# A graph transformer layer pair with LayerNorm: the input's second use read from a turned copy in DRAM, added by DMA

### Which function is being tuned?

```python
def hgt_layer(x, ntype, src, dst, etype, Wk, Wq, Wv, Wa, pri, Watt, Wmsg, skip):
    k, q, v = typed_linear(x, ntype, Wk), typed_linear(x, ntype, Wq), typed_linear(x, ntype, Wv)   # (n, H, HD)
    k_e, q_e, v_e = k[src], q[dst], v[src]
    # kw, mv: k_e @ Watt[:, etype], v_e @ Wmsg[:, etype], head by head
    a = jnp.sum(kw * q_e, axis=-1) * pri.T[etype] / SQRT_D
    ea = jnp.exp(a - segment_max(a, dst)[dst])
    attn = ea / segment_sum(ea, dst)[dst]
    h = segment_sum((mv * attn[:, :, None]).reshape(-1, H * HD), dst)
    h = typed_linear(h, ntype, Wa)
    alpha = sigmoid(skip)[ntype][:, None]
    return h * alpha + x * (1.0 - alpha)

h = x
for l in range(2):
    h = hgt_layer(h, ...)
out = _layernorm(x + h)
```

### What was edited?

The copy of x that the last stage adds is no longer loaded in rows. In layer 0, SyncE stores each turned group of 512 nodes of `x_t` to DRAM (`x_cols`), and VectorE's scaling of a block waits for it. In layer 1, just ahead of the gathers of the last chunk, GpSimd issues two DMAs, each over half of the columns, that read `x_cols` and add it to `x_t` in SBUF (`accum_op=ALU.add`); GpSimd waits for them at the end of the edge stage. The last stage loses its three loads and one of the five matmuls of every tile.

```diff
--- before.py
+++ after.py
@@ -131,6 +131,7 @@
     table = nc.dram_tensor("kv_table", [NPAD * ET, ROW], F32).ap()
     queries = nc.dram_tensor("queries", [NPAD, D], F32).ap()
     tile_ends = nc.dram_tensor("tile_ends", [2, NG * P], I32).ap()
+    x_cols = nc.dram_tensor("x_cols", [P, N], F32).ap()
     places = nc.dram_tensor("places", [TILES, TE], BF16).ap()
     edge_masks = nc.dram_tensor("edge_masks", [TILES, M_W], BF16).ap()
     tile_masks = nc.dram_tensor("tile_masks", [NCH, R_W], F32).ap()
@@ -162,13 +163,12 @@
 
         node_sems = {n: sem(n) for n in (
             "w_in", "bd_zero", "bd_scaled", "masked", "tables_kv", "kvq_done", "kv_sb", "q_sb", "tables_mm", "evac_act",
-            "evac_dve", "query_out", "acc_zero", "wa_in", "neg_exp", "gates", "wa_scaled", "x_scaled", "cols_masked", "mixed", "x_new")}
+            "evac_dve", "query_out", "acc_zero", "wa_in", "neg_exp", "gates", "wa_scaled", "x_scaled", "cols_kept", "cols_masked", "mixed", "x_new")}
         node_sems["table_out"] = [sem(f"table_out_{i}") for i in range(2)]
         edge_sems = edge_semaphores(sem)
         out_sems = {n: node_sems[n] for n in ("cols_masked",)}
         out_sems |= {n: sem(n) for n in (
             "last_mask", "rows_done", "aggr", "stats", "eps", "root", "inverse", "shifts", "normed")}
-        out_sems["x_rows"] = [sem(f"x_rows_{i}") for i in range(2)]
         out_sems["stored"] = [sem(f"stored_{i}") for i in range(2)]
         for l in range(L):
             with ExitStack() as first:
@@ -177,9 +177,9 @@
                     prep = Prepare(nc, lambda n, shape, dt: sb(n, shape, dt, first), sem, banks, x, src, dst, etype, ntype, x_t, acc,
                                    ntype_b, edge_ix, windows, ident, ramp, tile_sel, head_sel, head_rep, head_exp, head_sum, lane,
                                    tile_ends, places, edge_masks, tile_masks)
-                tables(nc, l, node_sems, banks, x_t, acc, ntype_b, Wk, Wq, Wv, pri, Watt, Wmsg, Wa, skip, w_h, rest, table, queries, prep)
+                tables(nc, l, node_sems, banks, x_t, acc, ntype_b, Wk, Wq, Wv, pri, Watt, Wmsg, Wa, skip, w_h, rest, table, queries, prep, x_cols)
             edges(nc, l, edge_sems, banks, acc, edge_ix, windows, ident, ramp, tile_sel, head_sel,
-                  head_rep, head_exp, head_sum, lane, table, queries, places, edge_masks, tile_masks, x_t, ntype_b, rest, Wq)
+                  head_rep, head_exp, head_sum, lane, table, queries, places, edge_masks, tile_masks, x_t, ntype_b, rest, Wq, x_cols)
             if l == L - 1:
                 node_rows(nc, out_sems, banks, x_t, acc, ntype_b, ident, w_h, x, out)
 
@@ -451,7 +451,7 @@
             last.then_inc(self.put, 1)
 
 
-def tables(nc, l, s, banks, x_t, acc, ntype_b, Wk, Wq, Wv, pri, Watt, Wmsg, Wa, skip, w_h, rest, table, queries, prep):
+def tables(nc, l, s, banks, x_t, acc, ntype_b, Wk, Wq, Wv, pri, Watt, Wmsg, Wa, skip, w_h, rest, table, queries, prep, x_cols):
 
     with ExitStack() as ctx:
         def sb(name, shape, dt=F32):
@@ -515,12 +515,21 @@
                             sp.wait_ge(s["q_sb"], (l * QB + b + 1))
                             sp.dma_start(queries[bass.ds(b * NB, NB), :].rearrange("(i p) f -> p i f", p=P), q_rows[:, :, :]).then_inc(s["query_out"], 16)
 
+                def keep(g):
+                    n0, n1 = g * 512, min(N, (g + 1) * 512)
+                    sp.wait_ge(prep.put, TURN_AT["x", g] + 1)
+                    sp.dma_start(x_cols[:, n0:n1], x_t[:, n0:n1]).then_inc(s["cols_kept"], 16)
+
                 if prep:
+                    keep(0)
                     prep.load_x(sp, 1)
                     prep.load_ntype(sp, 1)
                     for b in range(NBLK):
                         prep.sp_block(sp, b)
+                        if b % 2 == 0 and b // 2 + 1 < NT_GROUPS:
+                            keep(b // 2 + 1)
                         store(b, b < QB)
+                    sp.wait_ge(s["cols_kept"], 16 * NT_GROUPS)
                     sp.wait_ge(prep.masks_out, 80)
                     sp.wait_ge(prep.windows_in, 16)
                 else:
@@ -583,6 +592,8 @@
 
                     x_b = x_t[:, b * NB:(b + 1) * NB]
                     dve.wait_ge(s["masked"], (blocks(b) + 1) * NT)
+                    if prep:
+                        dve.wait_ge(s["cols_kept"], 16 * (b // 2 + 1))
                     if b == 0:
                         dve.wait_ge(s["gates"], 3 * (l + 1))
                     v.tensor_scalar(x_b, masked[b % 2][:, 0, :], rest[:, 0:1], None, ALU.mult).then_inc(s["x_scaled"], 1)
@@ -791,7 +802,7 @@
 def edge_semaphores(sem):
     one = ["indexed", "onehot_dist", "onehot", "spread_dist", "spread_made", "q_spread", "q_spread_sb", "keys_t", "products",
            "scores", "messages",
-           "summed", "added", "stat_steps", "pe_steps", "act_steps", "carry_init", "late_wq", "late_masked", "late_scaled", "late_mm", "late_sb"]
+           "summed", "added", "stat_steps", "pe_steps", "act_steps", "carry_init", "late_wq", "late_masked", "late_scaled", "late_mm", "late_sb", "x_added"]
     s = {n: sem(n) for n in one}
     for n in ("masks_in", "places_in", "late_out"):
         s[n] = [sem(f"{n}_{p}") for p in range(2)]
@@ -801,7 +812,7 @@
 
 
 def edges(nc, l, s, banks, acc, edge_ix, windows, ident, ramp, tile_sel, head_sel, head_rep, head_exp,
-          head_sum, lane, table, queries, places, edge_masks, tile_masks, x_t, ntype_b, rest, Wq):
+          head_sum, lane, table, queries, places, edge_masks, tile_masks, x_t, ntype_b, rest, Wq, x_cols):
 
     with ExitStack() as ctx:
         def sb(name, shape, dt=F32):
@@ -913,6 +924,9 @@
                         for i in range(2):
                             pool.wait_ge(s["late_out"][i], 16 * ((late_before(NBLK) + 1 - (i + QB) % 2) // 2))
                     pool.nop(nofuse=True)
+                    if l == L - 1 and isinstance(ch.turn, int) and ch.c == NCH - 1:
+                        for n0, n1 in ((0, N // 2), (N // 2, N)):
+                            pool.dma_start(x_t[:, n0:n1], x_cols[:, n0:n1], accum_op=ALU.add, max_dma_last_dim=4096).then_inc(s["x_added"], 16)
                     for q in range(NQ):
                         if isinstance(ch.turn, int) and ch.c == NCH - 1 and q == NQ - 1:
                             continue
@@ -924,6 +938,8 @@
                                                     bass.IndirectOffsetOnAxis(ap=ix[ch.tri][:, j:j + 1], axis=0)).then_inc(s["rows_in"][ch.tri][q], 16)
 
                 over_chunks(pool, l, body)
+                if l == L - 1:
+                    pool.wait_ge(s["x_added"], 32)
 
             @block.scalar
             def _(act):
@@ -1328,7 +1344,6 @@
             return ctx.enter_context(nc.sbuf_tensor(f"last_{name}", shape, dt))
 
         masked = [sb(f"masked{i}", [P, NT, GN]) for i in range(2)]
-        rows = sb("x_rows", [P, XT, D])
         eps = sb("eps", [P, 1])
         stats = [sb(f"stats{i}", [P, GT, 6]) for i in range(2)]
         mv = [sb(f"mv{i}", [P, GT, 2]) for i in range(2)]
@@ -1352,9 +1367,6 @@
             @block.sync
             def _(sp):
                 full = XT - 1
-                for i, (t0, t1) in enumerate(((0, GT * 2), (GT * 2, full))):
-                    sp.dma_start(rows[:, t0:t1, :], x[t0 * P:t1 * P, :].rearrange("(t p) f -> p t f", p=P)).then_inc(s["x_rows"][i], 16)
-                sp.dma_start(rows[0:XR, full, :], x[full * P:N, :]).then_inc(s["x_rows"][1], 16)
                 for g in range(groups):
                     sp.wait_ge(s["normed"], tiles_before(g + 1))
                     if g < groups - 1:
@@ -1437,11 +1449,9 @@
                 for g in range(groups):
                     if g >= 4:
                         pe.wait_ge(s["normed"], tiles_before(g - 3))
-                    pe.wait_ge(s["x_rows"][0 if g < 2 else 1], 16 if g < 2 else 32)
                     for k, (tile, n) in enumerate(tiles(g)):
                         to = row_ps[g % 4][0:n, k * D:(k + 1) * D]
-                        t_.matmul(to, ident[0:n, 0:n], rows[0:n, tile, :], start=True, stop=False)
-                        t_.matmul(to, x_t[:, tile * P:tile * P + n], ident[:, :], start=False, stop=False)
+                        t_.matmul(to, x_t[:, tile * P:tile * P + n], ident[:, :], start=True, stop=False)
                         for t in range(NT):
                             if k == 0 and t < NT - 1:
                                 pe.wait_ge(s["cols_masked"], masks_before + g * (NT - 1) + t + 1)
```

### What did one profiled run look like?

How to read it: one execution, slowest core, us unless ns; L and a number is a source line. 1 busy time by engine, 2 the same in 40 slices (tenths; PEclk the granted TensorE clock), 3 DMA queues, 4 the chain that set the end, 5 groups by cost and what they waited for, 6 DMA issues and landing times. The chain is left out here.

```text
span 4585.4 us, 126477 instructions
## 1 busy us (share of the span) xinstructions
PE 3738.6 (82%) x28362; PEld 3380.0 (74%) x28362; DVE 3523.3 (77%) x12416; ACT 3171.4 (69%) x7476; POOL 3121.9 (68%) x3300
## 2 busy tenths in 40 slices
PE   8787877877887888888798888887888878888887
PEld 6677777777777777777677777777777777777777
DVE  6677777777777777777777777777777777777787
ACT  3377777777777777777534777777777777777774
POOL 0277777777777777777304777777777777777773
PEclk9899999999999999999899999999999999899998
DMA  8776666666666666666367666666666666666662
GB/s 274 256 208 189 197 198 194 194 197 194 194 201 200 194 191 197 190 198 198 112 242 228 194 192 199 198 198 192 196 197 190 197 198 192 195 196 193 196 199 65
DMA packets 743322, 897.60 MB, mean 196 GB/s; under 512 B 120594, under 2 KB 598608, under 8 KB 742353
## 3 DMA queue, kind: packets, MB, share of 16 engines
q0 software_dynamic: 154752, 422.78, 32.6%
q1 hardware_dynamic: 576561, 459.69, 32.5%
q10 hardware_dynamic: 11040, 4.56, 0.4%
HBM read 795.21 MB, written 91.36 MB: 193 GB/s over the span
## 5 line engine op out<-in xcount | busy, mean ns | idle before, releaser
L923 POOL DMA_INDIRECT edge_kv<-kv_table,edge_ix x3224 | 3068.1, 952 | 1055.9 <-issue 915.9
L1065 PE MATMUL bank<-edge_onehot,edge_msg 128*128 128x128 f32 x6464 | 947.1, 300 | 197.3 <-DVE edge_msg L1178 194.1
L1187 DVE TENSOR_TENSOR acc<-acc,bank 128x128 f32 x3232 | 919.8, 285 | 205.0 <-PE bank L1070 76.4
L950 ACT ACTIVATE edge_dist<-ramp,edge_ix 128x128 bf16<-128x128 f32 x3232 | 1021.0, 388 | 0.0
L1065 PEld LDWEIGHTS bank<-edge_onehot,edge_msg 128*128 128x128 f32 x6464 | 849.9, 209 | 226.1 <-DVE acc L1187 105.7
L1034 PE MATMUL bank<-edge_spread,edge_qw 128*128 128x128 f32 x6464 | 912.5, 287 | 7.2 <-ACT edge_spread L964 5.8
L1052 PE MATMUL bank<-edge_prod,head_sum 128*128 128x128 f32 x6464 | 911.7, 292 | 0.3
L976 ACT ACTIVATE edge_qe<-bank 128x512 f32<-128x512 f32 x808 | 475.6, 589 | 597.2 <-PE bank L1034 583.0
L1034 PEld LDWEIGHTS bank<-edge_spread,edge_qw 128*128 128x128 f32 x6464 | 825.3, 200 | 25.6 <-ACT edge_spread L964 6.9
L1052 PEld LDWEIGHTS bank<-edge_prod,head_sum 128*128 128x128 f32 x6464 | 816.1, 202 | 17.9 <-DVE edge_prod L1171 0.7
L1044 PE MATMUL bank<-ident,edge_kv 128*128 128x128 f32 x3232 | 520.8, 286 | 229.6 <-DMA edge_kv<-kv_table,edge_ix 228.6
(11 more groups left out here) (152 smaller groups left out, 3454.3 us busy)
## 6 DMA issues: line engine op xcount, KB each, us to landing
edge_qw<-queries SPq DMA_DIRECT2D x3232, 64.0 KB
edge_pl<-places SPq DMA_DIRECT2D x202, 512.0 KB
kv_table<-tab_rows SPq DMA_DIRECT2D x100, 768.0 KB, 3.4
edge_kv<-kv_table,edge_ix POOLq DMA_INDIRECT x3224
edge_em<-edge_masks SPq DMA_DIRECT2D x202, 192.5 KB
queries<-edge_kv ACTq DMA_DIRECT2D x34, 128.0 KB, 2.5
edge_tm<-tile_masks SPq DMA_DIRECT2D x202, 4.0 KB
acc<-in_x SPq DMA_DIRECT2D x6, 512.0 KB, 5.7
```

The lines of the kernel that those rows point to most:

```text
L923: pool.indirect_dma_start(kv[ch.tri][:, j, :], None, table[:, :], bass.IndirectOffsetOnAxis(ap=ix[ch.tri][:, j:j + 1], axis=0)).then_inc(s ...
L950: last = a.activation(dist[q % 2][:, k, :], ramp[:, :], ACT.Abs, bias=rel[:, j:j + 1], scale=-1.0)
L1065: last = t_.matmul(ag_ps[q % 2][:, k * TE:(k + 1) * TE], msg[:, q * QT + k, :], onehot[ch.par][:, q * QT + k, :], start=True, stop=True)
L1187: v.tensor_tensor(acc[:, bass.ds(at[j], TE)], acc[:, bass.ds(at[j], TE)], ag_ps[q % 2][:, k * TE:(k + 1) * TE], ALU.add).then_inc(s["added ...
```

### How fast was the old version?

| | before |
|---|---|
| median time | 4589.82 us (4589.75 to 4593.08, 3 runs) |
| profiled execution | 4587.13 us, span 4585.4 us, granted clock 0.929 |
| busy share of the span | PE 82%, DVE 77%, ACT 69%, POOL 68% |
| DMA | 897.60 MB, mean 196 GB/s; software queue 32.6% of 16 engines' span, the larger hardware queue 32.5% |

### Did it help?

Change in run time: +0.18%.

The changed kernel takes 4598.17 us (median of 15 runs, 4594.9 to 4604.22) against 4589.96 us (15 runs on the same chips): a ratio of 1.0018, 95% interval 1.0011 to 1.0025, or 8 us slower. The profiled execution has a span of 4594.6 us against 4585.4, 9.2 us more.

| | before | after | difference |
|---|---|---|---|
| last table store of layer 0 issued | 187.5 | 192.7 | +5.2 |
| from the gather ahead of the last chunk's 12 to the start of the last stage | 4459.39 to 4517.87: 58.5 | 4465.01 to 4537.33: 72.3 | +13.8 |
| last stage, from its first GpSimd mask to the end | 67.5 | 57.3 | -10.2 |

The account below looks back on a forecast made before the run. The prediction took TensorE to bound the last stage before and VectorE after, with late gathers delaying the edge stage's end. It summed -9 + 10 + 6 = +7 us on 4589.8 to 4597 us, range 4582 to 4615.

Parts of the forecast that it names:

- the middle term: End of the edge stage: the last gathers land 5 to 25 us later, some 5 us absorbed, +10 us.
- The DMAs hold up the gathers: End of the edge stage: turning of keys waits for gathers, so gathers coming later behind the accumulating DMAs delay the end.
- Their price, 5 to 25 us of delay with 5 us absorbed, +10: End of the edge stage: last gathers land 5 to 25 us later, some 5 us of that absorbed, +10 us.
- An add may take twice a copy: Accumulating DMAs: 3.2 MB at 276 GB/s take 11.6 us; an add reading both sides may take twice that.
- It is their place in the queue ahead of the gathers: End of the edge stage: both accumulating DMAs are issued from the same queue ahead of the last 12 gathers.
- Layer 0, +6: Layer 0: 3.2 MB of stores join a stage already waiting for table stores; half of 11.6 us, +6 us.
- The last stage, VectorE takes over, -9: Last stage: TensorE saves 10.9 us plus up to 4.3, but VectorE's about 48 us becomes the bound, so only -9 us.
- The 44 us that were left for TensorE: Last stage: some 44 us of TensorE work remain after the change, against about 48 us for VectorE.
- The faster outcome that was named: DMAs share engines without holding up gathers, layer 0 hides its stores: 4580 us; faster by over 0.2% given 0.14.

### Why was the prediction right, and where its steps missed?

The prediction was the sum of three terms, -9 us in the last stage, +10 at the end of the edge stage and +6 in layer 0, so +7 us and 4597; the kernel took 4598.17 against 4589.96, +8.2 us. That the sum came this near is in part luck: the middle term was 3.8 us too small, and the last stage gained 1.2 us more than was said, for a reason that held only in part. The main cause of the slowdown is the place of the two accumulating DMAs: issued ahead of the last 12 gathers, in the same queue, they hold these back until the last of their own 3.2 MB is moved, and TensorE waits 13.8 us for the rows. With the same DMAs issued behind the last gather the kernel takes 0.9990 of the time before in place of 1.0018, 13 us less.

1. *The DMAs hold up the gathers.* Right. From the last gather ahead of the final 12 to the start of the last stage it took 58.5 us before, 72.3 with the DMAs ahead of the gathers, 57.8 without them and 58.9 with them behind.

2. *Their price, 5 to 25 us of delay with 5 us absorbed, +10.* The mechanism was right and this term too small: it measured +13.8. The step that missed is the slack. The rows of the last chunk's first four gathers landed 14.6 us later than in the kernel without the DMAs, inside the 5 to 25 us, and the stretch to the end of the stage was 14.5 us longer than there. The gathers already arrived just in time before (17.2 us of waits for them in 90 us), so a late one is paid almost fully. When the transfers were made shorter by 7.9 us, by plain copies in place of adds, the wait shrank by 7.8.

3. *An add may take twice a copy.* Right. The adds went in 1280 packets of 2500 bytes, 0.222 us each: 17.7 us of the 16 engines. The same 3.2 MB as plain copies took 8.7 us in GpSimd's queue (640 packets of 5000 bytes, 0.218 us each) and 8.2 us in ScalarE's (256 of 12,500, 0.515 us each). The smaller packets do not explain it: a gather's packet of 4096 bytes took 0.19 to 0.23 us in the same traces, as long as an add's of 2500. In the page "Collectives: The Full Stack", section "The bandwidth ceiling: the fold count and why AG ≠ RS ≠ AR", the Trainium skill says of the reducing step of a ring between cores that it is slower than a copy because it reads two sources, not because of the add itself. The factor of two measured here agrees, though no run here takes the read apart from the add.

4. *It is their place in the queue ahead of the gathers.* Right for the kernel as it stands, but another queue would not have saved it. Behind the adds in GpSimd's queue the first of the twelve gathers landed 16.8 us after its issue, with the last packet of the adds, where 2.8 us is usual. As plain copies the DMAs delayed the end of the stage by 6.8 us in GpSimd's queue and still by 4.8 in ScalarE's own, where gathers and copies interleaved and the first gather landed 5.9 us after its issue. So most of the delay of the plain copies stays whatever the queue, as the engines are shared. In "DMA: Bandwidth & Descriptors", section "Issuing engines are not separate DMA queues", the Trainium skill says that DMAs of all issuing engines run on the same 16 DMA engines and interleave; the copies on ScalarE's queue agree. The accumulating form was tried from GpSimd's queue only. GpSimd's 3.3 us of issue are not what held the gathers up: the fourth of them was issued at 4473.5 and landed 13.8 us later, in place of 2.7.

5. *Layer 0, +6.* Right. With the stores of the turned groups alone added to the kernel before, the time rose by 6.3 us (ratio 1.0014, 1.0005 to 1.0024) and the last table store went out 5.5 us later. The stage already waited for its stores: ScalarE 32.8 us before, 44.0 with them. The 6 us were half of what 3.2 MB take at the stage's 276 GB/s, a guess that came out. The edge stage behind could not make it up: its 1612 gathers leave GpSimd one every 1.26 us from the first to the last, 5.4 us later at the start and 6.4 at the end.

6. *The last stage, VectorE takes over, -9.* The size was nearly right, -10.2 us in the trace. The new bound was only half right: the two engines are level. The chain of waits runs 2.9 us through GpSimd's first mask, 5.7 through TensorE, 14.8 through VectorE's masks and moments, 26.5 through TensorE again, and some 7 us of closing work; TensorE was busy in 46.6 of the 47 us from 4540 us, and VectorE still waited 5.2 us for it. The gain is made up of TensorE's matmuls, 47.0 us from first to last in place of 55.8, and of the head, 2.9 us in place of 4.3: GpSimd's mask, hidden behind the load before, now stands there. The 44 us that were left for TensorE took no account of the lower clock of its first matmuls. In the 6 us from 4540 the granted clock was 0.54, near the 1.2 GHz level, after TensorE had been busy in 23.0 of the 37 us before the stage and had waited for GpSimd's mask; from 4546 it was 1.00, 2.4 GHz. Before, the first 5 us of matmuls, behind the wait for the load, stood at 0.58, so this costs both kernels about the same.

The faster outcome that was named, adds that share the engines without holding up the gathers and stores hidden in layer 0, did not come about in either half. With the adds behind the gathers, only they cost nothing that could be measured; with layer 0's 6 us still paid, 5 us remain as a gain.

### What carries over to other kernels?

A transfer is cheap or dear by when it runs: 3.2 MB of accumulating DMA cost 14 us ahead of gathers that were arriving just in time, and nothing that the runs could tell behind the last of them, where the DMA engines had little else to do. Moving a one-off transfer to another queue lets the gathers through beside it but does not take it off the engines. To find what a late transfer costs, ask when the first rows that someone waits for land: here the end of the stage moved by as much, within 0.4 us. A stage that is paced by the issue of its gathers carries any earlier delay to its end. When a small load and one matmul in five are traded for DRAM traffic in two other stages, price each stage by its own waits, and add the three prices; the average DMA load of 196 GB/s would have hidden two of the three terms.

### What did the runs show of the hardware?

- An accumulating DMA from DRAM into SBUF moved 200 to 213 GB/s of counted bytes when almost nothing else ran (behind the gathers, slices of 4500 to 4513 us). Its 3.2 MB went in packets of 2500 bytes whose times add up to 17.7 us of the 16 engines; those of the plain copy of the same bytes add up to 8.7 us in packets of 5000 bytes and 8.2 us in packets of 12,500.
- Gathers issued behind the accumulating DMAs in GpSimd's queue landed only when these were done (16.8 us after issue in place of 2.8); beside copies in ScalarE's queue the first landed after 5.9 us, before the copies were done.
- GpSimd spent 3.26 us to issue the two accumulating DMAs and 1.86 us for the two plain ones; ScalarE issued its two in 0.4 and 0.5 us.
